# A two-image conv-attention, Mamba and expert kernel: 24 small steps put into the scans, and a product written over its own operand

## The chip, the cores and the metric

One Trainium2 chip, the same program on all 8 cores, two images a core. The metric is the device time of the slowest core in microseconds, as the median of several runs. The engines are PE (TensorE), DVE (VectorE), ACT (ScalarE), POOL (GpSimd) and SP (SyncE, which issues DMAs).

## What is computed

```
x = window_attention_block(x)      # layernorm over channels, shifted 8x8 windows, 8 heads, projection, residual
x = x + fc2(gelu(fc1(layernorm(x))))              # 128 -> 512 -> 128
t = tokens(x)                      # 1024 tokens of 128 channels an image
t = t + core(layernorm(t))         # core(x) = mamba(xn) + flip(mamba(flip(xn))) + x
t = t + experts(layernorm(t))      # top 2 of 8 experts, 128 -> 256 -> 128, as a weighted sum over all 8
# mamba: in_proj, causal conv of 4 taps, silu, x_proj -> dt, B, C; dt = softplus(..)
#   h[s, t] = exp(dt[t] * A[s]) * h[s, t-1] + (dt[t] * x[t]) * B[s, t]      (16 states s, 256 channels)
#   y[t] = sum over s of h[s, t] * C[s, t] + D * x[t];   y * silu(z);   out_proj
```

The leading dimensions of the full input are 16 images of 128 channels and 32 x 32 pixels, in fp32.

## The kernel before

Each engine has its own instruction stream. One list, SCHEDULE, made by `schedule()` (L99 to L130), names stages with an image and a number in order; every engine walks through it and issues its own part of each stage, and semaphores tie the engines together. So the list sets the order within each engine, and nothing else does.

The order is: the attention head of both images, with fc1 and fc2 (L658 to L674 on PE, L983 on ACT, L1258 on DVE); ln3, projections, convs and dt of image 0; the scan of image 0; the same preparation for image 1, with out_proj, ln5, the gates and the first 16 expert steps of image 0 put between; the scan of image 1; the rest of the experts.

**A scan** has 32 steps (2 directions, 2 channel blocks, 8 pairs of states). With 64 channels and 2 states in the 128 partitions, a step covers two *units* of 128 x 1024. For step k:
- PE, `spread` (L761, matmuls of L778): spreads B of step k+1 over the partitions, into PSUM banks 6 and 7 (B_BANK).
- DVE, `product` (L1335, L1349): u*B of both units. Unit 0 goes to banks 2 and 3, unit 1 to banks 4 and 5. Then `states` (L1352, L1364): the scan instruction of both units, out of those banks, into six rotating buffers.
- ACT, `decays` (L1093, L1101): exp(dt*A) of step k+1. In the first 12 steps also the rest of softplus.
- POOL (L1562, L1570): h*C of both units, with C loaded by SP (`c_load`, L486, L498). In the first 15 steps also parts of softplus, and dt*x (L435).
- PE, `sum_states` (L793, L804): sums of step k-1 over states and units, in banks 0 and 1. At every eighth step `open_sum` (L791) begins a new sum with the skip product, after DVE's `gated` (L1370) has read the old one.
- SP: `double_first` and `double_second` (L409, L422) copy a unit's dt and u to the other half of the partitions; product k waits for them at k = 0, 8, 16, 24.

**An expert step** (`hidden`, `summed`) is a matmul of PE (L861), a gelu of ACT (L1136), a multiplication with the token's weight for the expert (POOL L1591 for image 0, DVE L1446 for image 1; SP loads the weights spread over the partitions, L479, after a store of the gate rows, L474), and a matmul that adds to a sum (L873). Half an image has 16 such steps. `lag` is the number of steps between `hidden` and `summed`.

The waits of a step on DVE, before:

```
# product(img, k, i), i = 0 then 1, both ahead of states(0) and states(1)
dve.wait_ge(h_scanned, signal(h_scanned, img, unit(k - 1, i) + 1))
# states(img, k, i)
dve.wait_ge(ub_ready, signal(ub_ready, img, n + 1))
# spread(img, k) on PE
pe.wait_ge(ub_ready, signal(ub_ready, img, SPP * k))
```

## Time and profile before

| | |
|---|---|
| median of 3 runs | 828.21 us (827.93 to 830.36) |
| the profiled execution | 826.32 us, span 824.6 us on the slowest core |
| spans of the 8 cores | 818.3 to 824.6 us |
| busy share of the span | PE 72%, DVE 75%, ACT 45%, POOL 56% |
| image 0's scan, first product to last sum | 177 to 400 us |
| image 1's scan | 494 to 716 us |

The profile is of one execution, on its slowest core. A row of the timeline merges instructions of one line that follow each other; "x2" is their number and the duration is that of all. An fp32 matmul appears as two instructions. A row of windows has the stretch, its length, the busy time (and number of instructions) of PE, PE's weight loads, DVE, ACT and POOL in that order, PE's granted clock as a share of full, the DMA engines' busy share and GB/s. What stands in brackets is idle time of the engine just before, and the engine and line that ended it.

### The profile page before, as it was taken

What the parts mean: (1) busy time and instruction counts of PE and PEld (TensorE: products, weight loads), DVE (VectorE), ACT (ScalarE), POOL (GpSimd) and SP (SyncE); (2) the same over time, 40 slices, a digit from 0 to 9 for tenths busy, and PEclk for the clock granted to TensorE, in tenths of its full rate; (3) what the DMA queues carried; (4) which work ended last, traced back from release to release, by engine and by line L of the source; (5) the groups of instructions that cost most, each with busy time, mean ns of one, the idle gap of its engine ahead of it and who ended that gap; (6) DMA issues with size and microseconds to landing.
All of it is one profiled execution on the core that took longest, in us unless ns stands there. A gap on an engine that the chain in (4) does not pass through costs nothing.

```text
span 824.6 us, 6062 instructions; the slowest of 8 cores (818.3 to 824.6 us)
## 1 busy us (share of the span) xinstructions
PE 592.5 (72%) x1944; PEld 216.0 (26%) x1944; DVE 620.7 (75%) x528; ACT 373.4 (45%) x487; POOL 460.0 (56%) x261
## 2 busy tenths in 40 slices
PE   6856999826665565565898955666576666699998
PEld 2733443301111111111243311111111111244443
DVE  1598316969999899999449369999989999613443
ACT  4333647848473143332384549564243333053432
POOL 1594001218999977766206807999987767336000
PEclk9888999956677686676799966657656575699999
DMA  8000000143522662222003151542482222212422
GB/s 249 1 1 1 1 1 0 32 108 92 136 79 77 140 166 78 76 77 76 1 2 71 39 133 51 123 108 76 111 196 76 76 78 76 64 26 63 105 66 62
DMA packets 25265, 61.68 MB, mean 75 GB/s; under 512 B 3666, under 2 KB 4962, under 8 KB 25234
## 3 DMA queue, kind: packets, MB, share of 16 engines
q1 hardware_dynamic: 24370, 59.73, 28.6%
q10 hardware_dynamic: 864, 1.57, 1.0%
q8 instruction: 15, 0.25, 0.1%
q14 instruction: 16, 0.13, 0.1%
HBM read 47.07 MB, written 1.64 MB: 59 GB/s over the span
## 4 chain that ended last, share of the span: by engine, by line
PE 28%; DVE 25%; POOL 20%; issue 14%; DMA 6%; ACT 4%; SPq 1%; ACTq 0%; POOLq 0%; DVEq 0%
DVE arena L1364 13%; POOL arena L1570 11%; PE ps L873 6%; PE ps L861 5%; DMA arena<-arena 4%; DVE ps L1349 4%; POOL arena L1591 3%; ACT arena L1101 2%; PE ps L822 2%; POOL arena L1560 2%; PE ps L546 2%; PE ps L664 2%; POOL arena L1553 2%; PE ps L673 2%; POOL arena L1551 2%
## 5 line engine op out<-in xcount | busy, mean ns | idle before, releaser
L1570 POOL TENSOR_TENSOR arena<-arena 128x1024 f32<-128x1024 f32 x126 | 293.9, 2353 | 114.6 <-DVE arena L1364 110.4
L1364 DVE TENSOR_TENSOR_SCAN arena<-arena,ps 128x1024 f32<-128x1024 f32 x128 | 285.1, 2268 | 0.0
L1101 ACT ACTIVATE arena<-arena,a_neg 128x1024 f32<-128x1024 f32 x128 | 144.1, 1143 | 223.3 <-DVE arena L1364 163.4
L804 PE MATMUL ps<-arena,sum_w 128*64 128x512 f32 x512 | 194.3, 901 | 52.4 <-POOL arena L1570 48.6
L1349 DVE TENSOR_TENSOR ps<-arena,ps 128x1024 f32<-128x1024 f32 x128 | 149.5, 1213 | 17.9 <-DMA arena<-arena 17.9
L778 PE MATMUL ps<-parts,sel_bc 96*64 96x512 bf16 x256 | 57.4, 542 | 137.3 <-DVE ps L1349 136.7
L804 PEld LDWEIGHTS ps<-arena,sum_w 128*64 128x64 f32 x512 | 46.6, 193 | 161.2 <-issue 83.3
L1136 ACT ACTIVATE arena<-ps,vec 128x512 f32<-128x512 f32 x64 | 43.9, 687 | 87.4 <-PE ps L861 87.4
L1591 POOL TENSOR_TENSOR arena<-arena,w_head 128x512 f32<-128x512 f32 x32 | 46.9, 1466 | 61.4 <-ACT arena L1136 29.7
L873 PE MATMUL ps<-arena,w 128*128 128x512 f32 x128 | 66.6, 611 | 3.7 <-POOL arena L1591 3.7
L778 PEld LDWEIGHTS ps<-parts,sel_bc 96*64 96x64 bf16 x256 | 11.7, 130 | 217.9 <-DVE ps L1349 211.7
L861 PE MATMUL ps<-x_in,w 128*128 128x512 f32 x128 | 64.9, 602 | 0.0
L1446 DVE TENSOR_TENSOR arena<-arena,w_head 128x512 f32<-128x512 f32 x32 | 22.2, 693 | 32.0 <-ACT arena L1136 32.0
L1501 POOL TENSOR_TENSOR arena<-arena,head_mask 128x1024 f32<-128x1024 f32 x16 | 31.8, 2024 | 25.0 <-DVE arena L1196 25.0
L1534 POOL TENSOR_TENSOR y<-y,arena 128x512 f32<-128x512 f32 x4 | 5.1, 1272 | 62.1 <-DVE arena L1280 62.1
L1294 DVE SCALAR_TENSOR_TENSOR arena<-arena,vec 128x1024 f32<-128x1024 f32 x24 | 36.2, 1507 | 0.9
L873 PEld LDWEIGHTS ps<-arena,w 128*128 128x128 f32 x128 | 23.4, 192 | 39.7 <-issue 24.3
L861 PEld LDWEIGHTS ps<-x_in,w 128*128 128x128 f32 x128 | 24.4, 192 | 30.2 <-issue 28.7
L904 ACT ACTIVATE arena<-ps 128x512 f32<-128x512 f32 x16 | 9.6, 597 | 48.1 <-PE ps L546 48.1
L791 PE MATMUL ps<-arena,skip 128*128 128x512 f32 x32 | 28.9, 1057 | 0.8 <-DVE arena L1370 0.5
L609 PE MATMUL ps<-ident,arena 128*128 128x128 f32 x64 | 12.1, 338 | 16.3 <-POOL arena L1509 14.7
L1069 ACT ACTIVATE arena<-arena,eps 128x512 f32<-128x512 f32 x16 | 11.6, 722 | 19.5 <-POOL arena L1560 19.2
(159 smaller groups left out, 709.5 us busy)
## 6 DMA issues: line engine op xcount, KB each, us to landing
arena<-bc_dram SPq DMA_DIRECT2D x128, 256.0 KB, 4.0
arena<-arena SPq DMA_DIRECT2D x42, 256.0 KB, 3.8
w_head<-cw_dram SPq DMA_DIRECT2D x32, 256.0 KB, 3.6
arena<-arena ACTq DMA_DIRECT2D x6, 256.0 KB, 4.0
x_in<-in_x SPq DMA_DIRECT2D x2, 512.0 KB, 6.2
w<-in_W SPq DMA_DIRECT2D x1, 1024.0 KB
out<-y SPq DMA_DIRECT2D x4, 256.0 KB, 3.1
w_mamba<-in_mamba SPq DMA_DIRECT2D x1, 768.0 KB
```

The costliest lines, as they stand in the source:

```text
L778: mm = pe.matmul(ps[CG * j:CG * j + CG, B_BANK + hf, :], sel_bc[:, col:col + 1].to_broadcast([96, CG]), half(parts[:, d, :], hf), start=Tr ...
L804: mm = pe.matmul(ps[CG * i:CG * i + CG, Y_BANK + hf, :], sum_w[:], half(hb[:, unit(k, i) % NHB, :], hf), start=False, stop=(pr == PAIRS_S ...
L861: pe.matmul(ps[:, expert_bank(img, i), :], w1[:, e, 128 * hbk:128 * hbk + 128], half(xm[img], hf), start=True, stop=True).then_inc(e_psum, 1)
L873: pe.matmul(ps[:, ACC[hf], :], w2[:, e, hbk, :], hx[j % NX], start=False, stop=(e + hbk == EXPERTS)).then_inc(e_summed, 1)
L1101: act.activation(da[:, unit(k, i) % NDA, :], dt[d][:, SPP * b + i, :], ACT.Exp, scale=a_neg[:, d, SPP * b + i, pr:pr + 1]).then_inc(da_rea ...
L1136: act.activation(hx[i % NX], ps[:, expert_bank(img, i), :], ACT.Gelu, bias=b1[:, e, hbk:hbk + 1]).then_inc(e_act, 1)
L1294: ins = dve.scalar_tensor_tensor(dst, src, wk, dst, ALU.mult, ALU.add)
L1349: dve.tensor_tensor(u_banks(i), u[d][:, SPP * b + i, :], ps[:, B_BANK:B_BANK + HALVES, :].rearrange("p f t -> p (f t)"), ALU.mult).then_in ...
L1364: dve.tensor_tensor_scan(hb[:, n % NHB, :], da[:, n % NDA, :], u_banks(i), 0.0, ALU.mult, ALU.add).then_inc(h_scanned, 1)
L1501: pool.tensor_tensor(t.kx[:, p % BATCH], pair.unsqueeze(2).to_broadcast(shape), head_mask[:].unsqueeze(1).unsqueeze(3).to_broadcast(shape) ...
L1570: pool.tensor_tensor(hb[:, n % NHB, :], hb[:, n % NHB, :], cb[:, k % NC, :], ALU.mult).then_inc(hc_ready, 1)
L1591: pool.tensor_tensor(hx[i % NX], hx[i % NX], cwb[:, n % NW, :], ALU.mult).then_inc(e_weighted, 1)
```

## The change

Three things are done:

1. **16 expert steps of image 0 go into image 1's scan.** They leave the stretch between the scans and run at steps 15 to 30, one a step (`hidden` at k, `summed` at k + 2). Weighing stays on POOL. On PE `hidden` comes ahead of `spread`, `summed` behind `sum_states`. On ACT the gelu comes after the decays, with a table load ahead and one behind. SP stores the gate rows and loads the first three weights at step 14.
2. **fc1 and fc2 of image 1 go into image 0's scan**, in the same manner: 8 steps, k = 15 to 22; the two additions of the result (DVE, L1326) come at steps 21 and 25. Their input is kept in x_in1, ln2's product for image 1 being written there.
3. **Unit 0's u*B is written over B**, in banks 6 and 7; unit 1's goes to banks 2 and 3. This frees banks 4 and 5 for the steps of 1 and 2 (one bank for a hidden layer, one for a sum). Product 1 now goes first and product 0 waits for it, since it overwrites what product 1 reads; `spread` of the next step waits for unit 0's scan.

In SP's queue `double_second` now stands ahead of the C load of the same step.

```diff
@@ schedule @@
-    order += [("fc1 0", 0, 0), ("fc1 1", 0, 0), ("fc1 0", 1, 0), ("fc2", 0, 0), ("fold mamba", 0, 0), ("ln3 centered", 0, 0),
-              ("fc1 1", 1, 0), ("ln3 rstd", 0, 0), ("fc2", 1, 0)]
+    order += [("fc1 0", 0, 0), ("fc1 1", 0, 0), ("fc2", 0, 0), ("fold mamba", 0, 0), ("ln3 centered", 0, 0), ("ln3 rstd", 0, 0)]
...
-    order += experts(0, range(0, E_CUT), lag=EARLY_LAG) + [("project 1", 1, 0), ("conv 1", 1, 0)]
-    order += experts(0, range(E_CUT, EHALF), lag=EARLY_LAG)
-    order += [("summed", 0, j) for j in range(EHALF - EARLY_LAG, EHALF - 2)]
+    order += [("project 1", 1, 0), ("conv 1", 1, 0)]
...
@@ banks of u*B @@
-            return ps[:, U_BANK + HALVES * i:U_BANK + HALVES * i + HALVES, :].rearrange("p f t -> p (f t)")
+            at = (B_BANK, U_BANK)[i]
+            return ps[:, at:at + HALVES, :].rearrange("p f t -> p (f t)")
@@ SP @@
                 for k in range(STEPS):
+                    for c in INPUTS_AT.get(k - 1, ()):
+                        double_second(sp, img, c)
                     if k + NC < STEPS:
                         c_load(img, k + NC)
-                    for c in INPUTS_AT.get(k - 1, ()):
-                        double_second(sp, img, c)
                     for c in INPUTS_AT.get(k, ()):
                         double_first(sp, img, c)
...
+                    if img and k == STEPS // 2 - 2:
+                        weights(0, range(NW))
+                    if in_scan(img, k) and (k - E_SCAN) % EBLK == 0 and k - E_SCAN >= EBLK:
+                        weights(0, [NW - 1 + (k - E_SCAN) // EBLK])
@@ PE, spread @@
-                    pe.wait_ge(ub_ready, signal(ub_ready, img, SPP * k))
+                    pe.wait_ge(h_scanned, signal(h_scanned, img, SPP * (k - 1) + 1))
@@ PE, scan @@
+                i = k - E_SCAN
+                if fc_step(img, k) is not None:
+                    fc_hidden(i)
+                if in_scan(img, k):
+                    hidden(0, i)
                 if k + 1 < STEPS:
                     spread(img, k + 1)
                 if k >= 1:
                     sum_states(img, k - 1)
+                if fc_step(img, k - E_SLAG) is not None:
+                    fc_summed(i - E_SLAG)
+                if in_scan(img, k - E_SLAG):
+                    summed(0, i - E_SLAG)
@@ ACT, scan @@
+                if in_scan(img, k):
+                    act.preload_act_table_set("gelu_and_others")
+                    hidden(0, k - E_SCAN)
+                    tables()
@@ DVE, product @@
-                if i == 0:
+                if i == SPP - 1:
                     dve.wait_ge(b_psum, signal(b_psum, img, k + 1))
...
-                else:
+                elif i:
                     dve.wait_ge(h_scanned, signal(h_scanned, img, unit(k - 1, i) + 1))
+                if i == 0:
+                    dve.wait_ge(ub_ready, signal(ub_ready, img, SPP * k + 1))
@@ DVE, states @@
-                dve.wait_ge(ub_ready, signal(ub_ready, img, n + 1))
+                dve.wait_ge(ub_ready, signal(ub_ready, img, SPP * (k + 1) - i))
@@ DVE, scan @@
+                    product(img, k, 1)
                     product(img, k, 0)
-                    product(img, k, 1)
...
+                    if fc_step(img, k - E_SLAG - 1) in (HID - 1, HALVES * HID - 1):
+                        fc_added((k - E_SLAG - 1 - E_SCAN) // HID)
@@ POOL, scan @@
+                if in_scan(img, k):
+                    hidden(0, k - E_SCAN)
```

How the instructions stand now, at three places. First DVE, one early scan step (L1349 and L1414 are the product, L1364 and L1427 the scan), before and then with the change:

```order
L1349 TENSOR_TENSOR ps<-arena,ps 128x1024 [waits h_scanned,b_psum]
L1349 TENSOR_TENSOR ps<-arena,ps 128x1024 [waits h_scanned]
L1364 SCALAR_TENSOR_TENSOR arena<-arena,ps 128x1024 [waits da_ready,ub_ready] x2
```

```order
L1414 TENSOR_TENSOR ps<-arena,ps 128x1024 [waits h_scanned,b_psum]
L1414 TENSOR_TENSOR ps<-arena,ps 128x1024 [waits ub_ready]
L1427 SCALAR_TENSOR_TENSOR arena<-arena,ps 128x1024 [waits da_ready,ub_ready] x2
```

The second product's wait is now for the first (`ub_ready` counts products), and the first one's `h_scanned` is for the scan just ahead.

Second, PE in the second half of image 1's scan around a step that opens a sum (L778 and L810 are spread, L791 and L823 skip, L804 and L836 the sum of the states):

```order
L778 MATMUL ps<-parts,sel_bc 64x512 x4
L791 MATMUL ps<-arena,skip 128x512 x2
L804 MATMUL ps<-arena,sum_w 64x512 x4
L778 MATMUL ps<-parts,sel_bc 64x512 x4
L804 MATMUL ps<-arena,sum_w 64x512 x4
```

```order
L909 MATMUL ps<-x_in,w1 128x512
L810 MATMUL ps<-parts,sel_bc 64x512 x4
L823 MATMUL ps<-arena,skip 128x512 x2
L836 MATMUL ps<-arena,sum_w 64x512 x4
L921 MATMUL ps<-arena,w2 128x512
L909 MATMUL ps<-x_in,w1 128x512
L810 MATMUL ps<-parts,sel_bc 64x512 x4
L836 MATMUL ps<-arena,sum_w 64x512 x4
```

Between one spread and the next, two full-width matmuls are added (L909 `hidden`, L921 `summed`).

Third, PE in the head, from fc1 to the first projection (L664 and L682 are fc1, L673 and L708 fc2, L546 and L564 the centering, L551 and L569 the variance, L704 and L739 the projection):

```order
L664 MATMUL ps<-arena,w_head 128x512 x12
L673 MATMUL ps<-arena,w_head 128x512 x8
L681 MATMUL ps<-vec,w_mamba 128x1 x8
L546 MATMUL ps<-y,center 128x512 x2
L664 MATMUL ps<-arena,w_head 128x512 x4
L551 MATMUL ps<-arena,mean_w 128x512 x2
L673 MATMUL ps<-arena,w_head 128x512 x8
L704 MATMUL ps<-x_in,w_mamba 128x512 x4
```

```order
L682 MATMUL ps<-arena,w_head 128x512 x8
L708 MATMUL ps<-arena,w_head 128x512 x8
L716 MATMUL ps<-vec,w_mamba 128x1 x8
L564 MATMUL ps<-y,center 128x512 x2
L569 MATMUL ps<-arena,mean_w 128x512 x2
L739 MATMUL ps<-x_in,w_mamba 128x512 x4
```

Image 1's 8 fc1 and 8 fc2 matmuls are gone from here, and the variance is directly followed by the projection.

## Rows read from the trace of the kernel before

**Rows 1.** Windows by stage: us, busy by engine, granted clock, DMA share, GB/s

```profile
177.20:396.40 219.20, 126.50 (x390) 31.59 (x390) 216.61 (x132) 95.67 (x104) 178.43 (x89) 0.69 0.37 94
396.40:493.90 97.50, 84.19 (x208) 33.09 (x208) 54.75 (x64) 51.09 (x76) 32.79 (x22) 0.92 0.24 52
493.90:713.00 219.10, 137.71 (x388) 34.16 (x388) 216.62 (x132) 96.95 (x105) 178.48 (x89) 0.64 0.40 97
713.00:824.60 111.60, 106.96 (x264) 46.44 (x264) 35.33 (x53) 41.88 (x59) 20.47 (x16) 0.95 0.26 59
```

**Rows 2.** DVE timeline in both scans: start, duration, line, forms, number, idle

```profile
286.67 2.36 DVE L1349 TENSOR_TENSOR ps<-arena,ps 128x1024 f32<-128x1024 f32 x2 [2.39 <-DMA arena<-arena]
...
316.54 4.45 DVE L1364 TENSOR_TENSOR_SCAN arena<-arena,ps 128x1024 f32<-128x1024 f32 x2
320.91 2.33 DVE L1349 TENSOR_TENSOR ps<-arena,ps 128x1024 f32<-128x1024 f32 x2
323.15 4.45 DVE L1364 TENSOR_TENSOR_SCAN arena<-arena,ps 128x1024 f32<-128x1024 f32 x2
...
603.35 2.36 DVE L1349 TENSOR_TENSOR ps<-arena,ps 128x1024 f32<-128x1024 f32 x2 [2.37 <-DMA arena<-arena]
```

**Rows 3.** Chain of waits, end of image 0's scan: start, us, what

```profile
392.65 2.27 DVE arena L1364
...
394.94 1.30 DVE arena L1384
```

**Rows 4.** DVE timeline, softplus of image 1, 512 columns each

```profile
478.50 0.69 DVE L1327 SCALAR_TENSOR_TENSOR arena<-arena 128x512 f32<-128x512 f32 x1
479.23 0.69 DVE L435 TENSOR_TENSOR arena<-arena 128x512 f32<-128x512 f32 x1
479.84 0.69 DVE L1323 SCALAR_TENSOR_TENSOR arena<-arena 128x512 f32<-128x512 f32 x1
```

**Rows 5.** PE timeline, scans of both images: B matmuls, sum, skip

```profile
323.30 0.62 PE L778 MATMUL ps<-parts,sel_bc 96*64 96x512 bf16 x4 [2.14 <-DVE ps L1349]
323.76 1.89 PE L804 MATMUL ps<-arena,sum_w 128*64 128x512 f32 x8
329.92 1.06 PE L778 MATMUL ps<-parts,sel_bc 96*64 96x512 bf16 x4 [4.28 <-DVE ps L1349]
330.77 3.62 PE L804 MATMUL ps<-arena,sum_w 128*64 128x512 f32 x8
...
556.95 3.67 PE L791 MATMUL ps<-arena,skip 128*128 128x512 f32 x4
```

**Rows 6.** Windows inside image 0's scan, the columns of rows 1

```profile
306.40:309.70 3.30, 0.00 (x0) 0.00 (x0) 3.30 (x3) 1.51 (x2) 3.30 (x2) 1.00 0.17 41
313.00:316.30 3.30, 0.46 (x2) 0.00 (x0) 3.30 (x3) 1.53 (x2) 3.30 (x2) 0.50 0.20 45
```

**Rows 7.** PE timeline in the head: fc1, then fc2, of image 1

```profile
120.55 3.60 PE L664 MATMUL ps<-arena,w_head 128*128 128x512 f32 x8
...
125.70 7.03 PE L673 MATMUL ps<-arena,w_head 128*128 128x512 f32 x16
```

**Rows 8.** DVE timeline between the scans (conv, remainder); then ACT (silu)

```profile
431.04 0.81 DVE L1291 TENSOR_SCALAR arena<-arena,vec 128x1024 f32<-128x1024 f32 x1
431.88 3.93 DVE L1294 SCALAR_TENSOR_TENSOR arena<-arena,vec 128x1024 f32<-128x1024 f32 x3
...
469.07 0.69 DVE L1305 TENSOR_TENSOR arena<-ps,parts 96x512 f32<-96x512 f32 x1 [10.97 <-ACT parts L1038]
...
470.59 2.00 ACT L1023 ACTIVATE arena<-arena 128x1024 f32<-128x1024 f32 x2
```

**Rows 9.** Groups of L1591, L1136 (ns min/median/max); DMA issues of the page

```profile
L1591 POOL TENSOR_TENSOR arena<-arena,w_head x32: 1261/1268/2040, 439.2 to 761.3; 128x512 f32<-128x512 f32 x32
...
L1136 ACT ACT_TABLE_LOAD  x4: 1283/1283/1283, 428.8 to 741.6; - x4
...
w_head<-cw_dram SPq DMA_DIRECT2D x32, 256.0 KB, 4.0
```

More of the change, by code:

```diff
@@ L47 @@
 THIRDS_AT = 10
+E_SCAN, E_SLAG = 15, 2
 EXPERTS, EBLK = 8, 2
@@ L51 @@
 LAG = 3
-E_CUT = 6
 NW = 3
 E_BESIDE = 2, 2, 2, 4, 2
-EARLY_LAG = 6
 NX = 8
@@ L114, in schedule @@
     order += [(st, img, 0) for st, img in between]
-    order += experts(0, range(0, E_CUT), lag=EARLY_LAG) + [("project 1", 1, 0), ("conv 1", 1, 0)]
-    order += experts(0, range(E_CUT, EHALF), lag=EARLY_LAG)
-    order += [("summed", 0, j) for j in range(EHALF - EARLY_LAG, EHALF - 2)]
+    order += [("project 1", 1, 0), ("conv 1", 1, 0)]
     for st in LAST:
         order += [(st, 1, 0)]
-        if st == "x_proj 0":
-            order += [("summed", 0, j) for j in range(EHALF - 2, EHALF)]
     order += [("scan", 1, k) for k in range(STEPS + 1)]
@@ L156, in at_step, with in_scan, fc_step @@
     return k // (BLK * PAIRS_S), k // PAIRS_S % BLK, k % PAIRS_S
+def in_scan(img, k):
+    return img == 1 and E_SCAN <= k < E_SCAN + EHALF
+def fc_step(img, k):
+    return k - E_SCAN if img == 0 and 0 <= k - E_SCAN < HALVES * HID else None
 def at_chunk(k):
@@ L285, in build @@
             t.bank = 4 - 4 * i
+            t.zn = x_in[1] if i else t.xr
             at_head.append(t)
@@ L663, in stage, with fc_hidden, fc_summed @@
                             pe.wait_ge(s.h_ready, j + 1)
-                        pe.matmul(ps[:, t.bank + j, :], fc1_t[:, j, :], half(t.xr, hf), start=True, stop=True).then_inc(s.fc1_psum, 1)
+                        pe.matmul(ps[:, t.bank + j, :], fc1_t[:, j, :], half(t.zn, hf), start=True, stop=True).then_inc(s.fc1_psum, 1)
                 return stage
+            def fc_hidden(n):
+                s, t = heads[1], at_head[1]
+                pe.wait_ge(s.zn_ready, HALVES)
+                if n:
+                    pe.wait_ge(s.h_ready, n)
+                pe.matmul(ps[:, H_BANK, :], fc1_t[:, n % HID, :], half(t.zn, n // HID), start=True, stop=True).then_inc(s.fc1_psum, 1)
+            def fc_summed(n):
+                s, j, hf = heads[1], n % HID, n // HID
+                pe.wait_ge(s.h_ready, n + 1)
+                if j == 0 and hf:
+                    pe.wait_ge(s.t_ready, hf)
+                mm = pe.matmul(ps[:, S_BANK, :], fc2_t[:, j, :], hx_scan[n], start=(j == 0), stop=(j == HID - 1))
+                if j == HID - 1:
+                    mm.then_inc(s.fc2_psum, 1)
             def fc2(img, k):
@@ L858, in hidden @@
                     pe.wait_ge(y_summed, signal(y_summed, 1, STEPS))
-                if i >= (behind if img else EHALF * hf + behind):
+                if img == 0 and i == EHALF + 1:
+                    pe.wait_ge(moe_out, 1)
+                if img == 0 and 0 < i <= EHALF:
+                    pe.wait_ge(e_act, signal(e_act, 0, i))
+                elif i >= (behind if img else EHALF * hf + behind):
                     pe.wait_ge(e_act, signal(e_act, img, i - behind + 1))
```

53 lines of the change are left out of this document (33 added, 20 removed).

## The prediction

> **What bounds the kernel now.** I read the windows by stage first [rows 1]. In both scans DVE is the full engine: 216.6 busy of 219.2 us in image 0's and 216.6 of 219.1 in image 1's. PE has 126.5 and 137.7 there, ACT 96 and 97, POOL 178. In the tail (713 to 824.6) PE has 107 of 111.6. Between the scans nobody is full: 97.5 us, PE 84, DVE 55, POOL 33. That is the stretch that the change empties, and the scans are what it fills.
>
> The DVE timeline of a scan step [rows 2] has two products (2.33 us for the pair) and two scans (4.45), and the next step's scans start 6.61 us after this one's. That holds for every step but one an image: product 16 waits 2.39 us for the doubling DMAs (2.37 in image 1) [rows 2]. So whatever lengthens a DVE step is paid 64 times; whatever fits into another engine's gaps of a scan is free.
>
> 2.33 and 4.45 are less than two durations. DVE starts an instruction while the previous one ends, unless it has to wait for that very one. The chain of waits shows it [rows 3]: the last scan starts at 392.65 and L1384, which waits for it, at 394.94, 2.29 later. Scans that nothing ties together start 4.45 - 2.27 = 2.18 apart. The softplus chain shows it for 512 columns [rows 4]: L1327 to L435, which waits for it, 0.73; L435 to L1323, which does not, 0.61. The price of waiting for one's own predecessor is 0.11 to 0.12 us here. Before, every wait of a step reaches past the predecessor: one independent instruction lies between.
>
> **The change, part by part.**
>
> *u*B over B (all 64 steps).* The order is now product 1, product 0, scan 0, scan 1. Product 1 waits for scan 1 of the step before; product 0 waits for product 1, since it overwrites the B that product 1 reads; scan 0 waits for product 0. All three are the instruction just ahead. Three waits a step, less the first of each image and less the 6 steps where the gating multiply stands between product 0 and scan 0: 62 behind a scan at 0.10 (2.29 against 2.19 in the steady step, 4.37 - 2.18 from rows 2) and 122 behind a product at 0.11. That is 6.2 + 13.4 = 19.6 us; the bounds are 18 and 23 (0.12 everywhere, rounded up). Writing the bank that is being read is not in the trace. Its nearest rows are the softplus instructions, which work in place in SBUF and take the same 0.69 us [rows 4]; I take 0, with 0 to 3 us.
>
> The Trainium skill speaks against this term. Its page "VectorE: DVE Perf Modes", section "The DRAIN you can't avoid", says that VectorE flushes its pipe after each op anyway and that a semaphore after each of 8 copies cost nothing extra. By it this term is 0. The trace does not agree: 0.73 against 0.61 us in [rows 4], and I go by the rows.
>
> *The B matmuls* (spread) no longer start when both products are done but when scan 0 is. They then have scan 1, about 2.2 us, to hide in. They take 0.62 us at full clock and 1.06 at half [rows 5], start some 0.1 after their release (scans start at 323.15, the B matmuls that the products released at 323.30), and fit if PE is free. What stands before them on PE is now the sum of the states two steps back, and in 24 steps two full-width fp32 matmuls more (hidden or fc1 in front, summed or fc2 behind).
>
> *PE in those 24 steps* (16 in image 1's scan, 8 in image 0's). An fp32 matmul is two instructions in the trace, 0.43 us each at full clock (8 in 3.60 [rows 7]), so 0.86. At full clock a step has 0.46 for spread (323.30 to 323.76), 1.89 for the sum, 0.86 twice: 4.1 us. At half clock 0.85, 3.62 and twice 1.84 (the two skip matmuls took 3.67): 8.15 us [rows 5]. The step is 6.61 + 0.32 = 6.93 us. PE's mean granted clock in the scans is 0.69 and 0.64 of full [rows 1] and more matmuls make idle stretches shorter, so I expect short stalls only: steps 17 and 25 also open a new sum with skip. I take 1.0 us in all, bounds 0 and 6 (the whole-stretch case is a rival).
>
> *POOL and SP in image 1's scan.* POOL gets 16 weighings of 1.27 us [rows 9], 20 us on top of 178 in a stretch that grows to 227: it fits. The first one comes at step 15 and waits for a load that SP issues only behind the store of the gate rows; a 256 KB load lands after 4.0 us [rows 9]. POOL may be some 5 us late once. The sum of step 16 that then comes late is wanted only ahead of step 19's B matmuls. I take 1.5 us, bounds 0 and 4.
>
> *ACT.* Each of the 24 steps adds a gelu, an estimated 0.7 us, and two table loads of 1.28 [rows 9]: 8 x 3.3 = 26 us in image 0's scan and 16 x 3.3 = 53 us in image 1's, on 96 and 97 busy of 219 [rows 1]. It fits between the decays, which may be made two steps ahead. 0.
>
> *DVE's own additions in the scan*: the two additions of image 1's fc2 were beside other work and are now in image 0's scan: 2 x 0.69 = 1.4 us.
>
> *The doubling wait.* The slower DVE arrives at product 16 about 16 x 0.32 = 5 us later, while the DMAs that it waited for hang on POOL's dt*x and on SP's order, not on DVE's pace alone, and SP now issues the second doublings ahead of the C load. The 2.39 and 2.37 us vanish: -4.8, bounds -4.8 and 0.
>
> *The head.* PE loses two lots of four fc1 matmuls of image 1 that stood in front of image 0's ln3: 16 instructions of 0.43, 6.9 us [rows 7]. The 8 fc2 matmuls (16 instructions, 7.03 us [rows 7]) were beside ln3's latency and their loss gives nothing. But without them PE is idle for some 6 us ahead of project 0. In the scan, the granted clock was 1.00 in a stretch without a matmul (306.4 to 309.7) and 0.50 (1.2 of 2.4 GHz) in one that followed, with 0.46 us of PE work [rows 6]; so project 0 may begin at half clock, up to 1.7 us for the four instructions that the first conv waits for. Term: -6.9 + 1.4 = -5.5, bounds -7 and -3.
>
> *Between the scans.* Before, the 16 weighings on POOL lie beside the convs, and x_proj 0 queues behind the experts on PE. After: gate rows end as before, conv starts at 431.04 [rows 8], four blocks of 0.81 + 3.93 with POOL quiet, less a little overlap 4.7 each, end at 449.8. ACT copies out project 1's last halves at the end of conv 0, 440.4, in an estimated 1.3 us (a 1024-wide silu takes 1.0), and two silus end at 443.8; x_proj 0 (8 instructions, PE idle before, so 3.6 to 7 us) ends at 447.4 to 450.8, with ACT's copies an estimated 1.2 later. So the first remainder, 469.07 before, comes at about 449.9, and the silus of direction 1, 470.59 before [rows 8], at 449 to 452. Everything behind is unchanged. Term -19, bounds -21 and -16.
>
> *The tail*: one matmul of 0.86 us and one addition stand at the end of scan 1 ahead of out_proj, half hidden: +0.4. PE's experts there are untouched.
>
> **Sum**: -5.5 head, +19.6 waits, +1.4 additions, -4.8 doublings, +2.5 PE and POOL, -19 between, +0.4 tail: -5.4 us. The profiled execution took 826.3 us (span 824.6), the median of the runs is 828.2; so 820.9 and 822.8 us. A measurement of this kernel can tell about 0.3%, 2.5 us, from no change.
>
> **Rivals.**
>
> (B) *A wait for one's own predecessor costs nothing* in the scan: the overlap of two instructions is then no gain but how the records are cut. The scan step stays 6.61 us, the sum is 19.6 lower: 803 us. Against it: the starts, not only the durations, lie further apart in [rows 3, 4], by as much for 1024 columns as for 512. Chance 0.08. It is what the section of the Trainium skill named above would make of the change.
>
> (C) *PE becomes the bound of the 24 steps.* Place: spread(k+1) behind sum, fc2 or summed, and hidden. Price: 8.15 - 6.93 = 1.2 us a step, 24 steps, 29 us less the first slack of 2: 27, and without the 2.5 counted above, 847 us. It decides where the granted clock in steps 15 to 32 stays under 4.1 / 6.93 = 0.59 of full. For it: some 3.3 us stretches of the scan show 0.50. Against it: stage means of 0.64 and 0.69, and a PE that is never idle. Chance 0.10; slower.
>
> (D) *The stretch between the scans does not shrink so far*, because PE at half clock and ACT's order hold x_proj 0, dt 0 and x_proj 1 back, or the doubling wait remains: 7 us less gain, 830 us, nothing to measure. For it: PE would be idle for 10 us ahead of x_proj 0, and what followed such idleness in the scan ran at half clock [rows 6]. Against: the convs hide most of x_proj 0 and are done no later. Chance 0.14.
>
> (A) is my forecast, chance 0.68, its own range 816 to 830.
>
> **Numbers.** Predicted 822.8 us. The range 808 to 834 leaves out B, C and little else, under 2 in 10. Faster by over 0.3% (below 825.7): 0.92 of A and B, 0.70. Within: 0.06 of A and most of D, 0.16. Slower: C, 0.02 of A and 0.02 of D, 0.14.
>
> **What the next profile would show.** Scan starts 6.93 us apart, products and scans of unchanged length (1.21, 2.27), pairs of products 2.45 rather than 2.33. No DMA wait at product 16. Between the last gating multiply of image 0 and image 1's first product some 19 us less; conv triples all 3.9. First scan about 174 rather than 179.4. PE's matmuls of steps 15 to 32 mostly at the short durations. I am wrong in the main step if the scan period stays 6.61, and in the balance if DVE's idle time in a scan exceeds 5 us, with PE as releaser.

## The result: 840.6 us, 1.25% slower

The changed kernel takes 840.58 us (median of four runs, 836.5 to 841.1), the kernel before 829.29 in the same comparison: ratio 1.0125, 95% interval 1.0087 to 1.0163. The profiled execution took 836.5 us, its span is 834.8 us on core 3. My forecast was 822.8 us and faster, with 834 as the upper end of the range. Both the sign and the range were wrong. In some executions part of the cores run some per cent slower at a lower granted clock; e5 to e8 below were taken on a chip where that held for the kernel before too (844.6 us), so these four are read by the stages of the other cores.

The windows by stage of the changed kernel (us, busy by engine with instructions, granted clock, DMA share, GB/s), the second scan cut at step 15; they answer to [rows 1]:

```profile
175.00:408.00 233.00, 139.25 (x420) 38.73 (x420) 226.17 (x134) 122.67 (x128) 178.70 (x89) 0.74 0.36 88
408.00:486.00 78.00, 58.79 (x142) 23.39 (x142) 46.48 (x64) 37.80 (x58) 7.13 (x6) 0.80 0.17 38
486.00:599.00 113.00, 61.66 (x182) 16.90 (x182) 109.19 (x64) 62.59 (x75) 101.64 (x56) 0.69 0.39 95
599.00:729.00 130.00, 91.58 (x280) 28.00 (x280) 117.70 (x70) 87.03 (x79) 96.67 (x50) 0.87 0.40 98
729.00:834.80 105.80, 102.37 (x256) 45.22 (x256) 34.85 (x54) 41.86 (x59) 20.48 (x16) 0.98 0.20 63
```

The stretch between the scans went from 97.5 to 78 us, as meant. The scans went from 219 to 233 and 243 us, and DVE is the full engine there as before (226 of 233). PE has 91.6 of 130 us in the steps with experts, at a granted clock of 0.87: it is not the bound.

The DVE timeline of the changed kernel (start, duration, line, forms, number, idle before and its releaser), first in image 0's scan, then the one long stall of image 1's; it answers to [rows 2]:

```profile
196.42 2.49 DVE L1414 TENSOR_TENSOR ps<-arena,ps 128x1024 f32<-128x1024 f32 x2
199.00 4.46 DVE L1427 TENSOR_TENSOR_SCAN arena<-arena,ps 128x1024 f32<-128x1024 f32 x2
203.57 2.49 DVE L1414 TENSOR_TENSOR ps<-arena,ps 128x1024 f32<-128x1024 f32 x2
206.15 4.46 DVE L1427 TENSOR_TENSOR_SCAN arena<-arena,ps 128x1024 f32<-128x1024 f32 x2
...
619.49 4.46 DVE L1427 TENSOR_TENSOR_SCAN arena<-arena,ps 128x1024 f32<-128x1024 f32 x2
630.65 2.49 DVE L1414 TENSOR_TENSOR ps<-arena,ps 128x1024 f32<-128x1024 f32 x2 [6.70 <-PE ps L810]
```

Scans start 7.15 us apart (206.15 - 199.00), not 6.93. From the scans to the products it is 4.57 (4.37 before), and from the products to the scans 2.58 (2.24 before). Of the 0.34 in the second stretch, 0.15 lie between the two products: the second starts 1.26 after the first (a pair of 2.49 with 1.23 for one; 2.33 with 1.22, so 1.11, before). So the three places cost 0.20, 0.15 and 0.19 us here, where I had 0.10, 0.11 and 0.11.

The stages, read from the DVE timeline of every core (first product; start of the first and the last pair of scans; last DVE instruction); the median of the eight cores and, last, the slowest core of each kernel:

| stage | before | after | median | slowest cores | predicted |
|---|---|---|---|---|---|
| start of the ln2 multiply (not changed) | 98.1 | 98.7 | +0.6 | +2.6 | 0 |
| from there to the first product | 78.8 | 74.1 | -4.7 | -4.7 | -5.5 |
| image 0's scans, first to last | 210.8 | 225.4 | +14.5 | +14.3 | +8.8 |
| last scans to image 1's first product | 102.3 | 83.0 | -19.3 | -20.5 | -19 |
| image 1's scans, first to last | 211.0 | 229.2 | +18.2 | +20.4 | +9.9 |
| from there to the end of DVE | 114.9 | 113.7 | -1.2 | -2.6 | +0.4 |

(With 0.4 before the first scans of each image, the slowest cores' column makes 10.3; the spans differ by 10.2, the medians of the runs by 11.3. In the predicted column image 0's scan is 9.8 for the waits, 1.4 for the additions and -2.4 for the doublings, image 1's 9.8 - 2.4 + 2.5.) Image 0's scans take 225.4 us in all eight cores; image 1's 225.1 to 233.5, and what differs is above all one stall of 0.3 to 8.8 us at the product of step 19.

That stall, in SP's queue, then on POOL, PE and DVE of core 3 (start, duration, and the idle time before):

```profile
605.07 2.23 SPq L490 DMA_DIRECT2D cw_dram<-both_t  x2
609.84 1.29 SPq L495 DMA_DIRECT2D w_head<-cw_dram  x3
...
615.03 1.27 POOL L1659 TENSOR_TENSOR arena<-arena,w_head 128x512 f32<-128x512 f32 x1 [10.77 <-DMA w_head<-cw_dram]
...
620.97 2.94 PE L836 MATMUL ps<-arena,sum_w 128*64 128x512 f32 x8 [2.11 <-POOL arena L1636]
623.84 2.07 PE L919 MATMUL ps<-both_t,b_rep 8*128 8x512 f32 x2
625.84 2.08 PE L921 MATMUL ps<-arena,w 128*128 128x512 f32 x2
627.70 1.92 PE L909 MATMUL ps<-x_in,w 128*128 128x512 f32 x2
629.55 1.06 PE L810 MATMUL ps<-parts,sel_bc 96*64 96x512 bf16 x4
```

SP stores the gate rows at 605.07 and can load from that store only at 609.84. POOL's first weighing (L1659) waits for the load, 10.8 us with h*C queued behind it. The sum (L836) waits for h*C until 620.97. Behind the sum in PE's order stand summed, hidden and the B matmuls (L810) that DVE needs. They run at half clock (the granted clock is 0.50 from 623.8 to 630.4 us): L921 takes 2.08 us where the next one takes 1.13, the B matmuls 1.06 where others take 0.62 [rows 5].

### The profile page after: what moved, and what is told of

It reads as the page before. It is cut to its first block, busy times and chain, and to the rows that moved or that the text cites. A ratio compares the mean times of both kernels' runs of the same rounds, so it can differ in the third digit from the quotient of the medians.

```text
span 834.8 us, 6111 instructions; the slowest of 8 cores (823.0 to 834.8 us)
## 1 busy us (share of the span) xinstructions
PE 582.3 (70%) x1944; PEld 218.9 (26%) x1944; DVE 631.2 (76%) x528; ACT 434.5 (52%) x533; POOL 454.0 (54%) x261
## 4 chain that ended last, share of the span: by engine, by line
DVE 39%; PE 28%; issue 15%; DMA 7%; ACT 4%; POOL 4%; SPq 2%; DVEq 0%; ACTq 0%; POOLq 0%
DVE arena L1427 16%; DVE ps L1414 16%; PE ps L921 5%; PE ps L909 5%; DMA arena<-arena 5%; POOL arena L1636 2%; PE ps L564 2%; PE ps L769 2%; PE ps L863 2%; PE ps L739 2%; PE ps L569 1%; PE ps L587 1%; DMA x_in<-in_x 1%; DVE arena L1287 1%; PE ps L752 1%
## 5 line engine op out<-in xcount | busy, mean ns | idle before, releaser
L1427 DVE TENSOR_TENSOR_SCAN arena<-arena,ps 128x1024 f32<-128x1024 f32 x128 | 285.7, 2273 | 5.0
L810 PE MATMUL ps<-parts,sel_bc 96*64 96x512 bf16 x256 | 56.4, 533 | 185.8 <-DVE arena L1427 185.8
L1414 DVE TENSOR_TENSOR ps<-arena,ps 128x1024 f32<-128x1024 f32 x128 | 157.2, 1228 | 27.9 <-DMA arena<-arena 12.1
L836 PE MATMUL ps<-arena,sum_w 128*64 128x512 f32 x512 | 170.1, 801 | 10.6 <-DVE arena L1449 6.9
L810 PEld LDWEIGHTS ps<-parts,sel_bc 96*64 96x64 bf16 x256 | 10.5, 124 | 254.8 <-DVE arena L1427 250.3
L836 PEld LDWEIGHTS ps<-arena,sum_w 128*64 128x64 f32 x512 | 46.9, 183 | 100.1 <-issue 87.0
L921 PE MATMUL ps<-arena,w 128*128 128x512 f32 x128 | 69.1, 630 | 0.0
L909 PE MATMUL ps<-x_in,w 128*128 128x512 f32 x128 | 67.7, 618 | 0.0
L1659 POOL TENSOR_TENSOR arena<-arena,w_head 128x512 f32<-128x512 f32 x32 | 40.8, 1274 | 38.3 <-ACT arena L1194 27.1
L1610 POOL TENSOR_TENSOR parts<-arena,eps 32x512 bf16<-32x512 f32 x4 | 4.1, 1031 | 65.9 <-DVE arena L1368 65.8
L909 PEld LDWEIGHTS ps<-x_in,w 128*128 128x128 f32 x128 | 25.1, 200 | 34.0 <-issue 33.2
L921 PEld LDWEIGHTS ps<-arena,w 128*128 128x128 f32 x128 | 23.5, 196 | 38.9 <-issue 36.0
L1357 DVE SCALAR_TENSOR_TENSOR arena<-arena,vec 128x1024 f32<-128x1024 f32 x24 | 30.8, 1285 | 0.9
L823 PE MATMUL ps<-arena,skip 128*128 128x512 f32 x32 | 28.4, 1044 | 0.0
```

The lines of the kernel that those rows point to most:

```text
L810: mm = pe.matmul(ps[CG * j:CG * j + CG, B_BANK + hf, :], sel_bc[:, col:col + 1].to_broadcast([96, CG]), half(parts[:, d, :], hf), start=Tr ...
L836: mm = pe.matmul(ps[CG * i:CG * i + CG, Y_BANK + hf, :], sum_w[:], half(hb[:, unit(k, i) % NHB, :], hf), start=False, stop=(pr == PAIRS_S ...
L909: pe.matmul(ps[:, expert_bank(img, i), :], w1[:, e, 128 * hbk:128 * hbk + 128], half(xm[img], hf), start=True, stop=True).then_inc(e_psum, 1)
L921: pe.matmul(ps[:, sum_bank(img, j), :], w2[:, e, hbk, :], hx(img, j), start=False, stop=(e + hbk == EXPERTS)).then_inc(e_summed, 1)
L1414: dve.tensor_tensor(u_banks(i), u[d][:, SPP * b + i, :], ps[:, B_BANK:B_BANK + HALVES, :].rearrange("p f t -> p (f t)"), ALU.mult).then_in ...
L1427: dve.tensor_tensor_scan(hb[:, n % NHB, :], da[:, n % NDA, :], u_banks(i), 0.0, ALU.mult, ALU.add).then_inc(h_scanned, 1)
```

## The experiments

Theory W: what is missing is the price of a wait for the instruction just ahead. Rivals were that product 0 overwrites the banks that it reads (P), that the matmuls moved into the scans lengthen the step, and that the stall is PE's own.

**e1: the waits alone, on the kernel before.**

```diff
-                    dve.wait_ge(h_scanned, signal(h_scanned, img, unit(k - 1, i) + 1))
+                    dve.wait_ge(h_scanned, signal(h_scanned, img, unit(k - 1, 1) + 1))
+                if i:
+                    dve.wait_ge(ub_ready, signal(ub_ready, img, SPP * k + 1))
...
-                dve.wait_ge(ub_ready, signal(ub_ready, img, n + 1))
+                dve.wait_ge(ub_ready, signal(ub_ready, img, SPP * k + SPP))
```

> The kernel before, banks and order untouched, with three waits a step moved onto the instruction just ahead on DVE: product 0 waits for scan 1, product 1 for product 0, scan 0 for product 1. Theory W (all of the longer step of the change, 7.15 us against 6.61, is the price of such waits): a step takes 7.15 us, 0.54 x 63 = 34 us more, less up to 4.8 where the doubling DMAs are no longer waited for: 858 to 864 us. Rival P (the waits cost 0.32 a step as I predicted, the rest is that product 0 writes the PSUM banks that it reads): 6.93 us a step, 844 to 850 us.

862.4 us, ratio 1.041 (1.0379 to 1.0440). Its DVE timeline:

```profile
203.54 4.46 DVE L1366 TENSOR_TENSOR_SCAN arena<-arena,ps 128x1024 f32<-128x1024 f32 x2
208.11 2.56 DVE L1351 TENSOR_TENSOR ps<-arena,ps 128x1024 f32<-128x1024 f32 x2
210.76 4.46 DVE L1366 TENSOR_TENSOR_SCAN arena<-arena,ps 128x1024 f32<-128x1024 f32 x2
```

A step is 7.22 us: waits alone cost 0.61, with no bank and no order changed. P is not needed. The 0.07 above 7.15 lie between the products (2.56 against 2.49 for the pair), where the second product has two waits here and one in the changed kernel.

**e2: u*B over B alone, on the kernel before**, nothing moved into the scans.

```diff
-            return ps[:, U_BANK + HALVES * i:U_BANK + HALVES * i + HALVES, :].rearrange("p f t -> p (f t)")
+            at = (B_BANK, U_BANK)[i]
+            return ps[:, at:at + HALVES, :].rearrange("p f t -> p (f t)")
...
+                if i == 0:
+                    dve.wait_ge(ub_ready, signal(ub_ready, img, SPP * k + 1))
```

> The kernel before with the first part of the change alone (u*B of unit 0 over B, order product 1, product 0, the B matmuls behind scan 0); experts and fc layers where they were. Both theories: a step of 7.15 us, 858 to 864 us. If the step is shorter, the matmuls that the change brought into the scans have a share in it.

859.0 us, ratio 1.0357 (1.0313 to 1.0400); a step is 7.15 us and the scans take 224.5 and 224.8 us. So the matmuls of the moved layers have no share in the early step of 7.15 us. This part alone costs 28 to 30 us, and with the moves the kernel is 18 us faster than this one (859.0 against 840.6, from two comparisons). Neither e1 nor e2 has a doubling wait left, with SP's order as before.

**e3: the gate rows stored and loaded earlier**, in the changed kernel.

```diff
-                    if img and k == STEPS // 2 - 2:
+                    if img and k == 7:
                         weights(0, range(NW))
```

> The changed kernel with the store of the gate rows and the first three weight loads issued at step 7 of image 1's scan, not at step 14. Theory L (the one stall of image 1's scan, 0.3 to 8.8 us by core, is POOL's first weighing waiting for a load that comes 10.8 us late): the stall is gone, image 1's scan is 225 us in all cores, 834 to 836 us against 840.6. Rival Q (PE itself is late there, with skip and a new sum in one step at half clock): the stall stays at 4 us or more, 840 us.

832.7 us, ratio 1.0039 (1.0016 to 1.0063), 7.9 us less than the changed kernel and a little below what I expected. Image 1's scans take 225.0 to 226.4 us in all cores. POOL's first weighing starts 115.5 us after the first scan instead of 126.4, and waits for nothing:

```profile
600.20 4.67 POOL L1636 TENSOR_TENSOR arena<-arena 128x1024 f32<-128x1024 f32 x2 [0.40 <-DVE arena L1427]
604.84 1.26 POOL L1659 TENSOR_TENSOR arena<-arena,w_head 128x512 f32<-128x512 f32 x1
```

At step 19, 0.3 to 1.7 us of waiting for PE remain in image 1's scan, and up to 1.3 in image 0's; I had given PE 1.0 in all. So Q has at most this small share.

**e4: product 0 in the state buffer**, in the changed kernel: no wait on the predecessor, no bank needed.

```diff
+        def ub(k, i):
+
+            return u_banks(i) if i else hb[:, unit(k, i) % NHB, :]
...
-                dve.tensor_tensor_scan(hb[:, n % NHB, :], da[:, n % NDA, :], u_banks(i), 0.0, ALU.mult, ALU.add).then_inc(h_scanned, 1)
+                dve.tensor_tensor_scan(hb[:, n % NHB, :], da[:, n % NDA, :], ub(k, i), 0.0, ALU.mult, ALU.add).then_inc(h_scanned, 1)
```

> The changed kernel, but u*B of unit 0 is written into the state buffer of its unit (SBUF) and the scan runs in place there; order product 0, product 1, scan 0, scan 1 and the waits of the kernel before, none on the instruction just ahead. Theories W and P both: a step of 6.61 us again, 0.54 x 63 = 34 us less than the changed kernel, with the stall of image 1's scan kept or grown by some us: 806 to 812 us. Rival S: DVE's writes to SBUF beside POOL's cost what they gain, or PE cannot follow at 6.61 us in the 24 full steps: above 820 us.

890.5 us, ratio 1.074 (1.0708 to 1.0773): the time of rival S, and by far. The page's groups (busy us, mean ns, idle before):

```profile
L1635 POOL TENSOR_TENSOR arena<-arena 128x1024 f32<-128x1024 f32 x126 | 319.7, 2557 | 87.4 <-DVE arena L1426 82.6
L1426 DVE TENSOR_TENSOR_SCAN arena<-arena 128x1024 f32<-128x1024 f32 x64 | 192.3, 3005 | 0.0
L1426 DVE TENSOR_TENSOR_SCAN arena<-arena,ps 128x1024 f32<-128x1024 f32 x64 | 144.3, 2255 | 0.0
```

The same scans with their shortest, median and longest time in ns:

```profile
L1426 DVE TENSOR_TENSOR_SCAN arena<-arena x64: 2278/2562/4495, 177.8 to 770.2; 128x1024 f32<-128x1024 f32 x64
```

The scan with both inputs in SBUF takes 3.0 us in the mean (2.28 to 4.5), the one with an input in PSUM 2.26 as ever, and POOL's multiply 2.56 instead of 2.36. Where POOL was idle for the whole of such a scan, it took 2.28, so working in place costs nothing; every longer one had POOL at work beside it. The Trainium skill has this on the page "SBUF — State Buffer", section "Who interferes with whom": a DVE instruction with two SBUF inputs contends with a GpSimd instruction that reads SBUF, since its second input comes through the read interface that the two engines share. This trace agrees: of DVE's instructions in the step only the scan with two SBUF inputs grew. The product that writes to SBUF did not (1.19 us), so it is the reading and not the writing that S had named. The longer scans are 64 x 0.75 = 48 us. DVE's idle time in the two scans of the slowest core, in front of products and gating multiplies, is 18 and 25 us, and the waits that are gone give some 34 back: 57 of the 58 us against e3. What made DVE idle, in the trace, was PE and the doubling DMAs coming late; why they did was not taken apart.

**e5: the two bank pairs change places each step**, on e3: product 0 from B's pair to the other, product 1 over B, scan 0, scan 1, and the next B goes where scan 0 has read. (`tight` is true in every step of e5.)

```diff
+        def u_banks(img, k, i):
+
+            at = b_bank(img, k)
+            return pair((B_BANK + U_BANK - at, at if tight(img, k) else H_BANK)[i])
...
-                    product(img, k, 1)
                     product(img, k, 0)
+                    product(img, k, 1)
```

> The changed kernel with the early weights of e3, and the two bank pairs changing places each step: product 0 goes from the pair of B to the other pair, product 1 over B, scan 0, scan 1; the next B goes into the pair that scan 0 has read. Then only product 1 (behind product 0) and the next step's product 0 (behind scan 1) wait for the instruction just ahead; scan 0 and scan 1 have one between. Theory W (each such wait about 0.18 to 0.20 us, and they add up): a step of 6.96 us against 7.15, 12 us less than e3: 821 us. Rival V (what costs is the write over the pair that is being read): 7.15 stays, 833 us.

```profile
193.09 4.46 DVE L1447 TENSOR_TENSOR_SCAN arena<-arena,ps 128x1024 f32<-128x1024 f32 x2
197.65 2.49 DVE L1434 TENSOR_TENSOR ps<-arena,ps 128x1024 f32<-128x1024 f32 x2
200.05 4.46 DVE L1447 TENSOR_TENSOR_SCAN arena<-arena,ps 128x1024 f32<-128x1024 f32 x2
```

A step is 6.96 us, as theory W gave it: the overwriting stays, the third wait is gone, and so is its 0.19. The scans take 220.2 us in image 0 and 220.0 in image 1 in the cores without a stall, 5 less than in e3. The whole kernel took 836.2 us (830.0 to 849.5) beside 844.6 for the kernel before, ratio 0.987 (0.9805 to 0.9935): the 821 us that I expected were not seen on this chip.

**e6 and e12: the same, but only where the banks are lent** (steps 15 to 25 and 15 to 31); elsewhere product 1 goes to banks 4 and 5.

```diff
+        def tight(img, k):
+
+            return E_SCAN <= k < E_SCAN + (EHALF + 1 if img else HALVES * HID + E_SLAG + 1)
```

> As e5, but only in the steps in which banks 4 and 5 are lent to the fc layers or experts (15 to 25 of image 0, 15 to 31 of image 1); in the other 36 steps product 1 goes to banks 4 and 5, as before, and nothing waits for the instruction just ahead. Theory W: 36 steps of 6.61 and 28 of 6.96; against e3 36 x 0.54 + 28 x 0.19 = 24.8 us less, less up to 4.8 that the doubling waits of step 16 give back: 808 to 813 us, faster than the kernel before by 2%. Rival: POOL, ACT or PE can't follow the 28 full steps at 6.96 us, and stalls as in the changed kernel come back: above 818 us.

> The kernel of e6 once more, since the chip of e5 to e8 was disturbed and gave no verdict for it. By its stages in that profile (head 74, scan 213.6 to 215, between 79 to 85, scan 215.5 to 217.5, tail 112.5 to 114 us) 806 to 812 us, ratio 0.97 to 0.98 to the kernel before.

e6's four runs lie between 809.9 (the profiled one) and 856.8 us, too far apart for a comparison. e12: 809.9 us median, ratio 0.9775 (0.9749 to 0.9800). Image 0's scans take 213.6 to 214.9 us, image 1's 214.2 to 218.3.

**e7 and e8: the fc layers of image 1 back in the head**, on e6 and on e3.

```diff
-    return k - E_SCAN if img == 0 and 0 <= k - E_SCAN < HALVES * HID else None
+    return None
```

(and the two layers back at their old places in the schedule.)

> As e6, with the fc layers of image 1 back in the head, so that image 0's scan has only steps of 6.61 us. From the parts: head +4.7, the two additions -1.4, 11 steps x 0.35 = -3.9: 0.6 us less than e6, no difference that can be measured. If it is slower by 3 us or more, the fc layers are worth moving even at their price in the scan.

> The kernel of e3 with the fc layers of image 1 back in the head and nothing else: what this part of the change is worth. From the parts: head +4.7 us, two additions of 0.7 less in image 0's scan: 3.3 us more than e3, 836 us. If the head term was an artefact of the cores' start, no difference: 832 us.

The whole times are 868.4 us for e8 (836 expected) and 828.8 for e7; in two cores of e8's profile and in six of e7's the head took 90 us, and these are left out here. In the other six cores of e8 the head takes 78.4 to 79.0 us (73.8 to 75.5 in e3) and image 0's scans 224.5 (225.4): the fc part of the change brings 4.6 and costs 0.9, so 3.7 us. In the two other cores of e7 the head gives the same back (78.8), and image 0's scans shrink from 213.6 to about 210.2, 3.4: in the mixed version the fc layers are worth some 1 us.

**e9 to e11: two needless waits ahead of each scan.** In e9 on the kernel before; on e3 ahead of the wait for the product (e10) and behind it (e11).

```diff
+                dve.wait_ge(late, 16 * LATE)
+                dve.wait_ge(early, 16 * EARLY)
                 dve.wait_ge(ub_ready, signal(ub_ready, img, SPP * (k + 1) - i))
                 dve.wait_ge(da_ready, signal(da_ready, img, n + 1))
```

> The kernel before with two waits more ahead of every scan, on semaphores that have long had their value. Theory X (a wait instruction costs 0.05 us only where it stands behind a wait for the instruction just ahead, since DVE has then nothing running): here nothing waits for the instruction just ahead, so a step stays 6.61 us. Rival: every wait instruction costs time wherever it stands: a step of 6.7 us or more.

> The kernel of e3 with the same two waits ahead of the wait for the product. Theory X: they stand between product and scan where scan 0 waits for the instruction just ahead, but are passed while the product still runs, so nothing: 7.15 us a step; if, as the third step of e1 suggests (2.65 us from the pair of products to the scans once there is a y_summed wait, 2.60 without), they cost even there, 7.25 us.

> The kernel of e3 with the same two waits behind the wait for the product. Theory X: they are passed only when the product is done, with DVE empty: 0.05 to 0.06 us each, 7.26 us a step. Rival (the whole 0.19 is the pipe that has to empty and fill again, and wait instructions are free): 7.15 us.

e9: 6.62 us a step, 830.2 us. e10, DVE timeline:

```profile
197.80 4.46 DVE L1429 TENSOR_TENSOR_SCAN arena<-arena,ps 128x1024 f32<-128x1024 f32 x2 [0.23 <-DVE ps L1414]
202.37 2.49 DVE L1414 TENSOR_TENSOR ps<-arena,ps 128x1024 f32<-128x1024 f32 x2
205.09 4.46 DVE L1429 TENSOR_TENSOR_SCAN arena<-arena,ps 128x1024 f32<-128x1024 f32 x2 [0.23 <-DVE ps L1414]
```

7.29 us a step, 840.3 us in its one run. e11:

```profile
198.41 4.46 DVE L1429 TENSOR_TENSOR_SCAN arena<-arena,ps 128x1024 f32<-128x1024 f32 x2
202.98 2.49 DVE L1414 TENSOR_TENSOR ps<-arena,ps 128x1024 f32<-128x1024 f32 x2
205.56 4.46 DVE L1429 TENSOR_TENSOR_SCAN arena<-arena,ps 128x1024 f32<-128x1024 f32 x2
```

7.15 us, 833.0 us in its one run. In the code it is the other way round than theory X had it: two waits written behind the one that really waits cost nothing, and the same two ahead of it cost 0.14 us together. Where no wait is for the instruction just ahead, they cost nothing (e9).

The order in the code is not that of the instruction stream, though. The trace also has a record of each wait instruction, which the timeline leaves out. In all these kernels the wait that stands first in the code rides on the DVE instruction itself, and the others become wait instructions ahead of it, up to two waits in one. So the wait for the instruction just ahead can stand at four places, and each has its own price. The last column is the time from the recorded end of the instruction just ahead to the start of the one that waits, the same within 0.01 us in nearly every step of the run's trace:

| where the wait for the instruction just ahead stands | which run shows it | us |
|---|---|---|
| there is none | all pairs before; scan 0 in e5 | -0.08 to -0.09 |
| on the waiting instruction itself | second product in the changed kernel, e2 and e5; L435 and L1384 before | +0.035 |
| in the last wait instruction ahead | scan 0 in the changed kernel, e2 and e11 | +0.09 |
| the same, alone in it | first product in the changed kernel; both products of e1 | +0.105 |
| in a wait instruction with another one behind it | scan 0 in e10 | +0.23 |

e10 and e11 have the same two wait instructions ahead of scan 0. In e11 the real wait is in the second, in e10 in the first, and the second is then passed only when the product is done. In the stream, therefore, theory X was right in its kind: a wait instruction costs where it stands behind the wait that really waits, 0.14 us here, and not the 0.05 or 0.06 each that X gave. The runs that were to test it put the wait instructions where the code did not show them.

**e13 and e14: the real wait first.** The new theory Y, in e3 and in e12.

```diff
+                dve.wait_ge(ub_ready, signal(ub_ready, img, SPP * (k + 1) - i))
                 if i == 0:
                     if n >= NHB:
                         dve.wait_ge(y_summed, signal(y_summed, img, k - NHB // SPP + 1))
...
-                dve.wait_ge(ub_ready, signal(ub_ready, img, SPP * (k + 1) - i))
```

(and `h_scanned` ahead of `dup` and `b_psum` in the product.)

> The kernel of e3 with the order of the waits of one DVE instruction changed: the wait for the instruction just ahead is now the first (ub_ready before y_summed for scan 0, h_scanned before b_psum for product 1). Theory Y (a wait instruction that stands ahead of a wait for the instruction just ahead costs 0.06 to 0.07 us, as e10 shows, and one behind it nothing, as e11 shows): two such places a step, a step of 7.02 us against 7.15, 8 us less than e3: 825 us. Rival Z (the two waits of e10 cost for another reason, such as the code's length, and what the change pays is 0.19, 0.16 and 0.19 whatever the order): 7.15 us, 833 us.

> The kernel of e6 and e12 with h_scanned before b_psum for product 0. Theory Y: 0.07 us less in each of the 28 steps in which product 0 waits for the instruction just ahead, 2 us: 808 us, ratio 0.975. Rival Z: as e12, 810 us.

e13, DVE timeline:

```profile
202.29 2.49 DVE L1414 TENSOR_TENSOR ps<-arena,ps 128x1024 f32<-128x1024 f32 x2
204.81 4.46 DVE L1427 TENSOR_TENSOR_SCAN arena<-arena,ps 128x1024 f32<-128x1024 f32 x2
209.31 2.49 DVE L1414 TENSOR_TENSOR ps<-arena,ps 128x1024 f32<-128x1024 f32 x2
211.84 4.46 DVE L1427 TENSOR_TENSOR_SCAN arena<-arena,ps 128x1024 f32<-128x1024 f32 x2
```

7.03 us a step (7.02 expected), 825.2 us, ratio 0.9961 (0.9945 to 0.9976), where e3 has 832.7 and 1.0039. The waits now cost 0.13 (4.50 against 4.37), 0.15 and 0.13 (2.52 against 2.24, less that 0.15). In this run's trace each of the three rides on the waiting instruction, and all three of these start 0.035 us after the end of the one ahead: rival Z is out. e14: 807.1 us, ratio 0.9741 (0.9717 to 0.9764), the best version, 2.6% faster than the kernel before (its interval still overlaps that of e12, so the 0.07 us are shown by the steps and not by the whole time). Its steps are 6.62 us where the banks are free and 6.89 where they are lent:

```profile
565.91 4.46 DVE L1450 TENSOR_TENSOR_SCAN arena<-arena,ps 128x1024 f32<-128x1024 f32 x2
570.28 2.48 DVE L1437 TENSOR_TENSOR ps<-arena,ps 128x1024 f32<-128x1024 f32 x2
572.67 4.46 DVE L1450 TENSOR_TENSOR_SCAN arena<-arena,ps 128x1024 f32<-128x1024 f32 x2
577.16 2.49 DVE L1437 TENSOR_TENSOR ps<-arena,ps 128x1024 f32<-128x1024 f32 x2
579.56 4.46 DVE L1450 TENSOR_TENSOR_SCAN arena<-arena,ps 128x1024 f32<-128x1024 f32 x2
```

**e15: SP's order alone**, on the kernel before.

```diff
+                    for c in INPUTS_AT.get(k - 1, ()):
+                        double_second(sp, img, c)
                     if k + NC < STEPS:
                         c_load(img, k + NC)
-                    for c in INPUTS_AT.get(k - 1, ()):
-                        double_second(sp, img, c)
```

> The kernel before with SP's order of the change alone: the second doublings ahead of the C load. If this order is what took the doubling wait of product 16 away, both waits are gone and the time is 4.8 us less, 824 to 825 us; if it was DVE's later arrival (8 us by step 16), they stay at 2 to 2.5 us in each image: no difference, 829 us.

826.7 us, ratio 0.9975 (0.9956 to 0.9994). No product waits for the doublings any more, in any core, so the order is enough. But only 2.1 us of the 4.8 arrive. In every core the gating multiply right behind now waits for PE, 1.1 to 3.1 us in all scans but one; in core 0:

```profile
289.07 2.35 DVE L1349 TENSOR_TENSOR ps<-arena,ps 128x1024 f32<-128x1024 f32 x2
292.95 1.22 DVE L1370 TENSOR_TENSOR arena<-arena,ps 128x1024 f32<-128x1024 f32 x1 [1.54 <-PE ps L804]
```

## Why the prediction was wrong

**The step that failed: "62 behind a scan at 0.10" and "122 behind a product at 0.11", 19.6 us in all.** Image 0's scans grew by 14.5 us, with 0.9 of additions in it (e8) and a doubling wait of 2.3 gone from it: 15.9 for the waits. Image 1's grew, in the core with the least stalls (225.05 with 0.8 of them), by 13.2 without these, and 15.5 with the doubling wait put back. That is 31 us for 19.6. The mechanism was the right one: e1 shows it with nothing else changed, and e5 takes one of the three away and gets its price back. The size was off by 0.22 us a step (0.54 for 0.32). Of this 0.13 is the form of waiting, and e13 takes it back: at two of the three places another wait stands first in the code (`b_psum` for product 1, `y_summed` for scan 0), so the one that really waits is in a wait instruction of its own. The rows that I took the price from have it the other way round: L1384 waits for `h_scanned` first and for C second [rows 3], L435 for `dt_ready` first and `xc_ready` second [rows 4]. The price was read from rows whose form of waiting is not that of the change. Another 0.04 is that this form costs 0.12 at each place (from 0.08 or 0.09 before the recorded end of the one ahead to 0.035 behind it), where I took 0.10 and 0.11. The last 0.05 is that the four instructions themselves are recorded longer: 1.23 and 1.23 for the products where it was 1.21 and 1.22, 2.29 and 2.26 for the scans where it was 2.28 and 2.26. e1 has the same durations with its banks unchanged, so the overwriting is not their cause; what is stays open.

The rule of the Trainium skill that I set against this term ("VectorE: DVE Perf Modes", "The DRAIN you can't avoid", where a semaphore after each of 8 copies cost nothing extra) does not hold in this kernel: e1 is 4.1% slower by waits alone. So rival B, at 803 us, is out.

**The stall on POOL and SP** was named with its place and its chain, and sized at 1.5 us within 0 and 4. It is 6.7 us on the slowest core and up to 8.8, and e3 gets 7.9 back. So this term was mis-sized too, beyond its bounds. I counted POOL as 5 us late. It was 10.8: 4.8 us from the store to the first load that must follow it (605.07 to 609.84), and 5.2 from there to the weighing. And what PE did behind it ran at half clock.

**PE in the 24 steps** (1.0 within 0 and 6): 0.3 to 1.7 us are left in e3. Rival C is out: it needed a granted clock below 0.59, and it is 0.87.

**The head** (-5.5) came out at -4.7 in the cores' median. The first centered multiply of image 0 comes 7.0 us sooner after the ln2 multiply of both images (22.6 instead of 29.6), and the first conv 1.5 us later after that (8.7 instead of 7.2), since the projection ran at half clock behind 6 us without a matmul, as foreseen with 1.4:

```profile
119.78 1.96 PE L569 MATMUL ps<-arena,mean_w 128*128 128x512 f32 x4
127.75 6.62 PE L739 MATMUL ps<-x_in,w_mamba 128*128 128x512 f32 x8 [6.02 <-DVE x_in L1345]
```

**Between the scans** (-19) it was -19.3 to -20.5, though the parts were not those I gave. The convs began 37.6 us after the last h*C multiply (445.11 - 407.51) where before it was 36.1, behind gate rows for which DVE waited 4.7 us on PE (3.0 before); from there to the first remainder it was the forecast 18.9. So rival D, that this stretch falls short, is out too. It answers to [rows 8]:

```profile
443.69 1.39 DVE L1504 COPY both_t<-ps 8x512 f32<-8x512 f32 x2 [4.68 <-PE ps L888]
445.11 0.81 DVE L1354 TENSOR_SCALAR arena<-arena,vec 128x1024 f32<-128x1024 f32 x1
...
463.98 1.28 DVE L1368 TENSOR_TENSOR arena<-ps,parts 96x512 f32<-96x512 f32 x2
```

The remainder follows the last conv at once, and no idle time is left behind the convs where 11 us were.

**The doubling wait** vanished, -4.8 as forecast. Of its two candidate reasons each is enough: e15 has SP's order alone, e1 and e2 have the later arrival of DVE alone. **The additions** cost 0.9, not 1.4; each stands between a scan and the product that waits for it. **The tail** was 1 to 3 us shorter, not 0.4 longer; that is no more than two profiles of the kernel before and its variants differ by (its cores show 112.3 to 116.2), and no part of the change was shown to cause it.

Summed for the slowest cores: -5.4 forecast, +12.2 for the waits (with 0.4 ahead of the first scan of each image), +4.7 for the stalls, +0.8 for the head, -5 for additions, the stretch between and the tail, make +7.3, and 2.6 of a later start of the profiled core, which no part of the change explains, +9.9 of the 10.2.

## What to carry to other kernels

On a full engine, count for every instruction of the inner step whether it waits for the one just ahead. Each such wait was 0.13 to 0.20 us here, and 64 steps made 30 us out of it. In code like this, write the wait that really waits first, so that it rides on the instruction; look in the trace where it landed, since the stream's order is not the code's; and take the price of a wait from a row with the same form. Give the scarce buffer up only in the steps that need it lent. This, the changing banks, the earlier loads and the order of the waits together turned +1.25% into -2.6%.

A load that must follow a store in the same queue is to be issued as soon as its data exist, not as soon as its space is needed.
